# The normalising stage between the attention block and the feed-forward layer: variance for length, squares on another engine, wider passes, no fences

### What does this kernel compute?

```python
# attention block: gives attn + h + x, where h is an MLP with GELU (W1, W2)
x1 = _layernorm(x + attention(x))               # eps 1e-5, no gain: the stage that is changed
# feed-forward layer
n   = maximum(norm(x1), 1e-12)                  # length of the token over its 128 features
xn  = x1 / n * gamma * sqrt(128)
q   = xn @ wq.T                                 # scores against 2 x 8 x 32 keys, top 16 pairs
h   = gelu(xn . table_down[indices]) * softmax(scores)
out = _layernorm(x1 + sum(h * table_up[indices]))
```

### What was edited?

The length of a token is no longer summed from the squares of x2. It is taken from the variance: with v the variance of u, the squared length of x2 is 128 v / (v + eps), so xn = u gamma sqrt(128) / sqrt(128 v). One floor on v stands for the floor on the length. So the second squares, the second set of matmuls and one VectorE pass per chunk are gone, and xn is made from u. The first squares go to GpSimd, which squares chunk c-2 after it splits chunk c in the MLP's loop, and writes them over `aT`. The eight variance matmuls follow the MLP on TensorE. VectorE copies the variance of two chunks out of PSUM, and Ln, Exp and the products take 1,024 columns at a time. Both fences are gone. TensorE runs the first four hidden blocks of the first chunk between the scores of tile 0 and of tile 1, and the first copies of xn for the scores wait for the first pair of chunks alone. `LOOP_ALIGN`, a count of padding semaphore increments at the start of VectorE's program, goes from 40 to 48.

```diff
+PAIRS4 = T // L
-LOOP_ALIGN = 40
+LOOP_ALIGN = 48
...
+        len_pair = [cut(work, 1024 * n, 1024) for n in range(3)]
+        rs_pair = [cut(work, 3072 + 1024 * n, 1024) for n in range(3)]
...
# SyncE
+            sp.wait_ge(S["xn_done"], 1)
+            for t in range(AHEAD):
+                copy_xn(t, t % 2)
             sp.wait_ge(S["x2_done"], CHUNKS)
             sp.wait_ge(S["xn_done"], CHUNKS)
-            for t in range(AHEAD):
-                copy_xn(t, t % 2)
...
# GpSimd
+            def square_u(c):
+
+                need_apart(pool, S["u_done"], c + 3, passed)
+                g.tensor_tensor(chunk(aT, c), chunk(uT, c), chunk(uT, c), ALU.mult).then_inc(S["usq_ok"], 1)
+
+            for p in range(2):
+                split_a(p, p)
+            with pool.Fori(1, B) as i:
+                for p in range(2):
+                    split_a(i * 2 + p, p)
+                    square_u(i * 2 + p - 2)
+            for p in range(2):
+                square_u(CHUNKS - 2 + p)
             split_xn(0)
             split_xn(1)
-            fence(pool, STAGES)
...
# TensorE
-            fence(pe, 3)
-
-
-            with pe.Fori(0, B // 2) as i:
-                for k in range(4):
-                    pe.wait_ge(S["usq_ok"], i * 4 + k + 1)
-                    one(ps[:, k, :], mean_m[:, :], sq[k]).then_inc(S["uvar_full"], 1)
-                for k in range(4):
-                    pe.wait_ge(S["x2sq_ok"], i * 4 + k + 1)
-                    one(ps[:, 4 + k, :], ones_m[:, :], sq[k]).then_inc(S["len_full"], 1)
-            fence(pe, STAGES)
+            for c in range(CHUNKS):
+                if c == CHUNKS - 2:
+                    pe.wait_ge(S["u_done"], 2 + CHUNKS)
+                pe.wait_ge(S["usq_ok"], c + 1)
+                one(ps[:, (c + 2) % CHUNKS, :], mean_m[:, :], chunk(aT, c)).then_inc(S["uvar_full"], 1)
+            pe.wait_ge(S["var_in"], PAIRS4)
...
                     for half in range(2):
                         scores(0, 0, half)
+                    pe.wait_ge(S["xn_lo_ok"], 1)
+                    hidden_blocks(0, 0, 0, range(4))
                     pe.wait_ge(S["sim_evac"], 1)
                     for half in range(2):
                         scores(1, 1, half)
-                    hidden_values(0, (0, 1))
+                    hidden_blocks(0, 0, 0, range(4, EB))
+                    pe.wait_ge(S["xn_lo_ok"], 2)
+                    hidden_blocks(0, 1, 1, range(EB))
...
# ScalarE
+            for j in range(PAIRS4):
+                r, n = rs_pair[j % 3], len_pair[j % 3]
+                act.wait_ge(S["var_in"], j + 1)
+                need(act, S["x2_done"], 2 * (j - 2))
+                f(r, n, ACT.Ln, bias=LN_EPS).then_inc(S["uvar_ln"], 1)
+                act.wait_ge(S["uvar_ln"], j + 1)
+                f(r, r, ACT.Exp, scale=-0.5).then_inc(S["urs_done"], 1)
+                f(n, n, ACT.Ln, scale=float(E)).then_inc(S["len_ln"], 1)
+                act.wait_ge(S["len_ln"], j + 1)
+                f(n, n, ACT.Exp, scale=-0.5).then_inc(S["rlen_ok"], 1)
...
# VectorE
+            def var_in(j):
+
+                dve.wait_ge(S["uvar_full"], 2 * j + 2)
+                need(dve, S["xn_done"], 2 * (j - 2))
+                v.tensor_scalar(len_pair[j % 3], two((2 * j + 2) % CHUNKS), LEAST_LEN ** 2 * LN_EPS / E, None,
+                                ALU.max).then_inc(S["var_in"], 1)
+
+            for j in range(3):
+                var_in(j)
+            for j in range(PAIRS4):
+                pair = slice(j * L, (j + 1) * L)
+                dve.wait_ge(S["urs_done"], j + 1)
+                v.tensor_tensor(x2T[:, pair], uT[:, pair], rs_pair[j % 3], ALU.mult).then_inc(S["x2_done"], 2)
+                dve.wait_ge(S["rlen_ok"], j + 1)
+                v.scalar_tensor_tensor(out=xnT[:, pair], in0=uT[:, pair], scalar=fgain[:, 0:1], in1=len_pair[j % 3],
+                                       op0=ALU.mult, op1=ALU.mult).then_inc(S["xn_done"], 2)
+                if j + 3 < PAIRS4:
+                    var_in(j + 3)
```

More of the change, by code:

```diff
@@ L204, in program @@
         newton = sq[4]
-        rlen = sq[4:] + rs[4:]
+        len_pair = [cut(work, 1024 * n, 1024) for n in range(3)]
+        rs_pair = [cut(work, 3072 + 1024 * n, 1024) for n in range(3)]
         pk = [cut(work, 1024 * p, L) for p in range(2)]
@@ L271, in program @@
             "zvar_used", "a_done", "ax_ok", "m_full", "m_done", "u_full", "u_done",
-            "usq_ok", "uvar_full", "uvar_ln", "urs_done", "x2_done", "x2sq_ok", "len_full", "len_ok", "len_ln",
-            "rlen_ok", "xn_done",
+            "usq_ok", "uvar_full", "var_in", "uvar_ln", "urs_done", "x2_done", "len_ln", "rlen_ok", "xn_done",
             "xn_hi_ok", "xn_lo_ok", "hid_full", "hid_done",
@@ L289, in program @@
         ENGINES = 4
-        STAGES = 4
         def fence(eng, n):
@@ L415, in _, with split_a @@
                 split_att(b)
-            with pool.Fori(0, B) as i:
-                for p in range(2):
[L418 to L425, removed]
+            def split_a(c, p):
+                pool.wait_ge(S["a_done"], 4 + c + 1)
+                pool.wait_ge(S["u_done"], c + 1)
+                g.tensor_copy(a_hi[p][:, :], chunk(aT, c)).then_inc(S["a_hi_ok"], 1)
+                need_apart(pool, S["a_hi_ok"], c + 1, passed)
+                g.tensor_tensor(a_lo[p][:, :], chunk(aT, c), a_hi[p][:, :].bitcast(F32),
+                                ALU.subtract).then_inc(S["a_lo_ok"], 1)
+            def square_u(c):
[4 more added lines that the diff above has]
+            with pool.Fori(1, B) as i:
+                for p in range(2):
+                    split_a(i * 2 + p, p)
+                    square_u(i * 2 + p - 2)
+            for p in range(2):
+                square_u(CHUNKS - 2 + p)
             split_xn(0)
             split_xn(1)
-            fence(pool, STAGES)
             def split_scores(t, q):
@@ L671, in _, with hidden_blocks @@
                     mm(ps[:, p, :], centre_r[:, :], ax_lo[p], start=False, stop=True).then_inc(S["u_full"], 1)
-            fence(pe, 3)
-            with pe.Fori(0, B // 2) as i:
-                for k in range(4):
-                    pe.wait_ge(S["usq_ok"], i * 4 + k + 1)
-                    one(ps[:, k, :], mean_m[:, :], sq[k]).then_inc(S["uvar_full"], 1)
-                for k in range(4):
-                    pe.wait_ge(S["x2sq_ok"], i * 4 + k + 1)
-                    one(ps[:, 4 + k, :], ones_m[:, :], sq[k]).then_inc(S["len_full"], 1)
-            fence(pe, STAGES)
+            for c in range(CHUNKS):
[4 more added lines that the diff above has]
+            pe.wait_ge(S["var_in"], PAIRS4)
+            def hidden_blocks(grp, c, p, blocks):
+                for n in blocks:
+                    pe.wait_ge(S["hid_done"], c * EB + n + 1)
+                    bank = ps[:, HB[grp][n % len(HB[grp])], :]
+                    mm(bank, down_hi[:, n, :], xn_hi[p][:, :], start=True, stop=False)
+                    mm(bank, down_hi[:, n, :], xn_lo[p][:, :], start=False, stop=False)
+                    mm(bank, down_lo[:, n, :], xn_hi[p][:, :], start=False, stop=True).then_inc(S["hid_full"], 1)
             def hidden_values(grp, pairs):
@@ L688, in hidden_values @@
                         pe.wait_ge(S["xn_lo_ok"], c + 1)
[L689 to L694, removed]
+                        hidden_blocks(grp, c, p, range(EB))
             def scores(t, q, half):
@@ L940, in _ @@
                     f(chunk(uT, c), ps[:, p, :], ACT.Identity, bias=cbias[:, 3:4]).then_inc(S["u_done"], 1)
-            fence(act, 3)
             act.preload_act_table_set("natural_log_exp_and_others")
[L945 to L960, removed]
@@ L961, in _ @@
-            fence(act, STAGES)
+            for j in range(PAIRS4):
[8 more added lines that the diff above has]
+                f(n, n, ACT.Exp, scale=-0.5).then_inc(S["rlen_ok"], 1)
@@ L963, in hidden_values @@
             def hidden_values(grp):
                 act.preload_act_table_set("gelu_and_others")
-                with act.Fori(grp * CG, (grp + 1) * CG) as c:
+                done = 0
+                if not grp:
+                    done = 1
+                    act.wait_ge(S["xn_done"], CHUNKS)
+                    for n in range(EB):
+                        act.wait_ge(S["hid_full"], n + 1)
+                        f(hidden[:, n, 0:CH], ps[:, HB[0][n % len(HB[0])], :], ACT.Gelu).then_inc(S["hid_done"], 1)
+                        if n == 3:
+                            scores_out(1, 1)
@@ L966, in hidden_values @@
+                with act.Fori(grp * CG + done, (grp + 1) * CG) as c:
                     for n in range(EB):
@@ L1036, in _ @@
                     scores_out(0, 0)
-                    scores_out(1, 1)
                 else:
@@ L1218, in _ @@
                 assert step.n == 4
-            fence(dve, 3)
             steps3 = steps_ax + B * 4
[L1223 to L1236, removed]
+            def var_in(j):
[14 more added lines that the diff above has]
```

(1 more changed line is left out.)

### Where does the old version spend its time?

The page is one execution under the profiler, slowest core; times in us unless marked ns, Lnnn a source line. Parts: engine busy times, 40 slices in busy tenths (PEclk is TensorE's granted clock), DMA queues, the critical chain, the costliest instruction groups (busy, mean ns, idle before and its releaser), DMA issues.

```text
span 865.9 us, 19041 instructions
## 1 busy us (share of the span) xinstructions
PE 795.6 (92%) x4467; PEld 612.2 (71%) x4531; DVE 638.3 (74%) x3425; ACT 703.3 (81%) x1239; POOL 371.3 (43%) x441
## 2 busy tenths in 40 slices
PE   5896899989856899999999999988999999999997
PEld 5332555756425678888888888866788888888885
DVE  3466566872066299999999999913999999999982
ACT  3885463454596899999999999959999999999995
POOL 0100005413121365565665656613556566565552
PEclk9998999999998999999999999989999999999999
DMA  8000000000000000000000000000000000000000
GB/s 217 1 0 0 0 1 0 0 1 0 0 0 16 1 7 11 14 15 9 9 18 9 9 18 10 11 13 6 2 15 16 9 9 18 9 9 18 6 7 14
DMA packets 23192, 11.43 MB, mean 13 GB/s; under 512 B 2396, under 2 KB 23024, under 8 KB 23152
## 3 DMA queue, kind: packets, MB, share of 16 engines
q1 hardware_dynamic: 23152, 10.98, 4.6%
HBM read 4.68 MB, written 2.10 MB: 8 GB/s over the span
## 4 chain that ended last, share of the span: by engine, by line
PE 81%; ACT 8%; DVE 5%; issue 3%; DMA 1%; SPq 1%; POOL 0%; DVEq 0%; ACTq 0%; POOLq 0%
PE ps L527 25%; PE ps L524 15%; PE ps L717 11%; PE ps L723 8%; PE ps L759 6%; PE ps L668 3%; PE ps L692 2%; PE ps L693 2%; PE ps L694 2%; ACT arena L877 1%; ACT arena L881 1%; PE ps L642 1%; PE ps L644 1%; PE ps L643 1%; DVE arena L1125 1%
## 5 line engine op out<-in xcount | busy, mean ns | idle before, releaser
L527 PE MATMUL ps<-ident,arena 128*128 128x128 f32 x1933 | 294.7, 275 | 8.7 <-DMA arena<-in_x 8.4
L527 PEld LDWEIGHTS ps<-ident,arena 128*128 128x128 f32 x1933 | 243.0, 142 | 50.5 <-issue 7.8
L992 ACT ACTIVATE arena<-ps,arena 128x512 f32<-128x512 f32 x384 | 277.3, 722 | 0.9 <-PE ps L723 0.8
L985 ACT ACTIVATE arena<-ps,arena 128x512 bf16<-128x512 f32 x384 | 274.9, 716 | 1.6 <-PE ps L717 0.9
L717 PE MATMUL ps<-sel,att_lo 128*128 128x512 f32 x384 | 190.7, 497 | 1.6 <-ACT arena L992 1.2
L458 POOL TENSOR_TENSOR arena<-arena 128x512 f32<-128x512 f32 x128 | 131.8, 1052 | 104.8 <-DVE arena L1279 100.2
L1347 DVE SCALAR_TENSOR_TENSOR arena<-ps,arena 128x512 f32<-128x512 f32 x128 | 95.7, 748 | 48.8 <-PE ps L524 48.3
L467 POOL TENSOR_TENSOR arena<-arena 128x512 f32<-128x512 f32 x64 | 81.9, 1280 | 102.1 <-DVE arena L1347 102.1
L723 PE MATMUL ps<-arena,neg_ident 128*128 128x512 bf16 x320 | 122.0, 381 | 1.6 <-ACT arena L985 1.6
L717 PEld LDWEIGHTS ps<-sel,att_lo 128*128 128x128 f32 x384 | 72.9, 190 | 18.6 <-ACT arena L992 13.3
L759 PEld LDWEIGHTS ps<-up,arena 128*128 128x128 f32 x512 | 76.1, 191 | 8.3 <-DVE arena L1354 2.0
(11 more groups left out here) (185 smaller groups left out, 1395.5 us busy)
## 6 DMA issues: line engine op xcount, KB each, us to landing
arena<-in_x SPq DMA_DIRECT2D x4, 512.0 KB, 6.3
arena<-xnT SPq DMA_DIRECT2D x32, 64.0 KB, 1.9
arena<-x2T SPq DMA_DIRECT2D x32, 64.0 KB, 1.8
out<-arena SPq DMA_DIRECT2D x32, 64.0 KB, 1.6
arena<-in_table_down SPq DMA_DIRECT2D x1, 512.0 KB
arena<-in_ffn_wq SPq DMA_DIRECT2D x1, 512.0 KB, 7.2
w<-in_W SPq DMA_DIRECT2D x2, 256.0 KB, 5.5
up<-in_table_up SPq DMA_DIRECT2D x1, 512.0 KB, 6.1
```

What stands on the lines that cost most here:

```text
L527: return mm(dst, src, idn, is_transpose=True, start=start, stop=stop, skip_group_check=True)
L985: f(pen[n % 2], ps[:, n % RING, :], ACT.Relu, bias=cutb[q][:, h:h + 1], scale=-BIG).then_inc(S["a_pen"], 1)
L992: f(mexp[n % 2], ps[:, n % RING, :], ACT.Exp, bias=nbias[q][:, h:h + 1]).then_inc(S["a_exp"], 1)
```

### What were the times without the change?

| | value |
|---|---|
| time, median of 3 runs | 868.99 us (867.04 to 873.53) |
| the profiled execution's own time | 867.64 us |
| its span in the profile | 865.9 us |
| granted TensorE clock, mean | 0.982 |
| TensorE busy | 795.6 us (92%) |
| ScalarE busy | 703.3 us (81%) |
| VectorE busy | 638.3 us (74%) |
| GpSimd busy | 371.3 us (43%) |

### What happened to the run time?

Run time went down by 2.5%.

The changed kernel took 848.33 us (median of 4 runs, 847.52 to 850.09), the kernel before, with one more run beside its three, 870.67 us (867.04 to 873.53). The ratio is 0.9745, with a 95% interval of 0.9713 to 0.9778: 22.3 us less. The profiled execution took 848.89 us. Of the 26 runs of the kernel before that were taken for this result and for the experiments, 13 took 867.0 to 869.6 us and 13 took 871.2 to 873.8.

What follows compares the result with a forecast made beforehand. ScalarE's 16 wide passes were taken to bound the stage to about 252 us, with the first GELU at 254.5 and the GELUs ending at 277 instead of 294.4: 17.4 us off 868.99 gives 851.5 us, range 847 to 856.5.

Steps and rivals of the forecast that it cites:

- the variance of the first two chunks: Start of the stage after the MLP: first pair copied out by about 234.8 us, as the square root's table load ends.
- 16 passes at 1.057 us: Stage after the MLP: ScalarE bounds it with 16 passes of 1,024 columns, 16.9 us, to about 252 us.
- The way to the first GELU: From the MLP's end to the hidden values: first GELU at about 254.5 us, instead of 272.85.
- the scores copy and the table load: Before the first GELU: scores copy 0.6 us and GELU table 1.28 us, counted with the last xn product.
- The 32 GELUs with the second scores copy: First hidden values: 22.5 us allowed, with TensorE restarting at a lower clock, ending at 277 instead of 294.4 us.
- GpSimd's squares: In the MLP: GpSimd, busy for 14 of 61 us, takes eight squares unnoticed.
- The rest of the run: Tiles behind the stage run as before; the first tile's selection on VectorE hides in 22 us of hidden values.
- The way to the other side: Loop of 32 tiles: moved code and padding stall 0.7 us a tile, 22 us, giving 874 us; slower by over 1%: 0.02.

### Why was the prediction right?

I had forecast 851.5 us in a range of 847 to 856.5, by 17.4 us saved; 848.33 us came out, 22.3 us less. The direction and the mechanism held. The gain came out 4.9 us larger than forecast: 2.1 us of it lie in the stretch that the change touches, where the steps had been sized too long, and 2.8 us outside it, where I had forecast nothing.

**The main cause.** Between the MLP's last matmul and the end of the first 32 GELUs of the hidden values ("the stretch") the kernel follows a chain in which ScalarE has the most to do. That stretch fell from 63.05 to 43.53 us, 19.5 us. Of these, 11.3 us are passes that ScalarE no longer runs (busy 50.28, then 38.98 us): 16 squares of 512 columns, which took 8.7 us (four groups of about 2.18; half are no longer needed, half went to GpSimd), and 2.6 us by running Ln and Exp in 16 passes of 1,024 columns (16.3 us) rather than 32 of 512 (16 pairs at 1.18, 18.9 us). The other 8.2 us are idle time of ScalarE (12.77, then 4.55 us), and 7.3 of them lie between the last Exp and the first GELU: ScalarE was idle there for 7.4 us, 5.18 and 2.16 of them waiting for scores, and is idle for under 0.1 us now.

**The parts, measured one by one.** With the old order of scores and hidden blocks put back into the changed kernel, the stretch grew by 8.1 us, 7.8 of them idle time of ScalarE, and the time by 9.6 us (857.88 against 848.33). With the first squares back on ScalarE it grew by 4.4 us, with passes of 512 columns by 4.0 (one run each), and the length from the variance alone took 2.25 us off the kernel before. Together 18.8 of the 19.5 us. The sum is rough: about 2 us of it came where TensorE ran at its lower clock (0.9 us with the squares back, 1.3 us with the narrow passes), and the fence ahead of the stage, 1.3 us, is not in it. So no part carries the gain alone; the order behind the stage, with the fence that stood in its way, is the largest. The new order, with the fence behind the stage gone, took 6.1 us off the stretch of the kernel before (the time was 862.38 us against 869.34), and both fences put back cost the changed kernel's stretch 5.6 us in one run.

**Where the stage starts and what bounds it.** I had said that the variance of the first two chunks would be copied out 3.4 us after the MLP's last matmul, just as ScalarE's table load ends, and that 16 passes at 1.057 us would then bound the stage. The first Ln started 3.40 us after it (237.31 - 233.91); the table load had ended 0.9 us before, and ScalarE waited for VectorE's copy. From there it had no wait over 0.1 us until the last Exp. The passes start 1.02 us apart on average, as an Ln starts before the Exp ahead of it has ended, so they took 16.3 us instead of 16.9. The Trainium skill, "ScalarE: Activation LUTs", section "What ACT_TABLE_LOAD costs", has 186 ns plus 0.833 ns per column for a pass with immediate operands, of which about 93 ns overlap with the next. The trace agrees on the pass, 1.04 to 1.06 us, and on the overlap where the next pass does not need the last one's result: an Ln starts 0.96 to 0.97 us after the Exp ahead of it, but an Exp 1.07 to 1.08 us after the Ln that it reads.

**The way to the first GELU.** I had put it at 254.5 us, 23.1 us after the MLP's last matmul; it came 21.6 us after it. Of these 1.5 us, 0.9 are the Ln and Exp passes, put at 17.2 us with the rounding to 252 and measured at 16.3. The other 0.6 are what I had added for the last xn product: the scores copy and the table load took 0.58 and 1.28 us back to back, as forecast, but the product ended at 255.10 us, under the table load, which ended at 255.49. The 32 GELUs with the second scores copy took 21.9 us where I had allowed 22.5. So the stretch, forecast at 45.6 us, was 43.5: 0.9, 0.6 and 0.6 us, 2.1 in sum.

**GpSimd's squares hide in the MLP.** I had said that they go unnoticed. From the first to the last matmul of the MLP's first layer it took 53.5 us in the changed kernel, 53.4 us in the kernel before, which has no squares on GpSimd, and 52.5 us in other kernels, both with such squares and without them.

**The rest of the run, which I had taken as unchanged.** In the two profiled executions it was not: the changed kernel reached the MLP's last matmul 2.5 us later, took 2.8 us less for the second group of hidden values, and 1.0 us more for the tiles behind it; the first 16 tiles took the same (274.7 us). Neither of the first two follows the change. That the three nearly cancel, so that the forecast of nothing came out 0.7 us off, is luck. In the projections, the first 12 matmuls took 7.11 us instead of 5.41; this is TensorE's timeline in the changed kernel and, in the second fence, in the kernel before (start, duration, line, operation, idle time ahead):

```profile
24.30 7.11 PE L535 MATMUL ps<-arena,wsq 128*128 x12 [2.02 <-DVEq L294]
```

```profile
23.87 5.41 PE L524 MATMUL ps<-arena,wsq 128*128 x12 [2.02 <-DVEq L294]
```

With the squares back on ScalarE they took 5.41 us, with the old order back 6.92, though nothing before the MLP differs between those kernels but the place of the code. TensorE had been idle for 2.02 us ahead of them, and the granted clock from 20 to 30 us was 0.83 in the changed kernel and 1.00 in the kernel before. The slower projections make 1.7 of the 2.5 us. The second group's hidden values follow, before and then after, in stretches of 33 us; the columns are the stretch, its length, then PE, PEld, DVE, ACT and POOL busy (instructions), granted clock, DMA share and GB/s:

```profile
562.00:595.00 33.00, 28.80 (x126) 23.23 (x126) 2.71 (x21) 21.71 (x36) 6.75 (x9) 0.90 0.03 8
```

```profile
545.00:578.00 33.00, 26.44 (x128) 21.61 (x129) 2.73 (x21) 24.47 (x41) 6.76 (x9) 1.00 0.03 9
```

From the table load ahead of these GELUs to the one behind them it took 26.05 us before and 23.25 after. It took 26.1 us with the squares back on ScalarE and 23.2 us with the fences back, neither of which touches that part. The Trainium skill, "TensorE: Matmul & The Clock Gate", section "What's actually happening", says that the number of matmuls at the lower level differs from run to run of one kernel. These rows fit that, but they are one profile each of several kernels that are alike in this part, so they do not show it of one kernel.

**From 18.8 to 22.3 us.** The profiled executions differ by 867.64 - 848.89 = 18.75 us. That of the kernel before lay 3.0 us under its median of 870.67, and that of the changed kernel lay 0.6 us above its own: 18.75 + 3.0 + 0.6 = 22.3 us. What the profiles show of the change itself is the 19.5 us of the stretch; the remaining 3 us lie in the spread of the kernel before (867 to 874 us), and the interval is wide: a ratio of 0.9713 to 0.9778 is 19 to 25 us. Whether the change has a part in the remaining 3 us is not shown.

**The way to the other side** that I had named, loops of the 32 tiles stalling by 0.7 us a tile because the code and VectorE's padding moved, did not happen, and no run here shows such a stall: the first 16 tiles took 274.73 us before and 274.75 after. Over all the kernels measured they took 274.7 to 275.4 us with the old padding of 40 and 274.3 to 275.1 with the new one of 48, so the padding gained nothing there. Its effect elsewhere was not tried by itself.

### What carries over to other kernels?

Read a short stage between two long ones by its busiest engine: add up that engine's passes and its waits, and both must fall for the stage to get shorter. Look first at what stands between the last result of the stage and the first pass of the next: an early copy and four matmul blocks issued ahead were worth 8.1 us here, beside 8.7 us for all the squares, and a fence in between took 4.4 us of it back. Compare variants by the stretch they touch, as the whole run moved by 3 us for other reasons.

### What did the runs show that was not expected?

A part that was made shorter or taken back did not always measure its bare sum of passes. In several kernels TensorE stood idle longer than in the one that they came from, and then ran for a while at the lower of its two levels (1.2 GHz, a granted clock of 0.50): after 8.39 us of idle time eight variance matmuls took 5.47 us instead of 3.70, with the length trick alone in the kernel before. With narrow passes in the changed kernel, TensorE's wait for the first scores copy was 6.71 us and the granted clock 0.50 for the next 4 us, which cost 1.3 us in the hidden values. So these parts measured 1 to 2 us off. That the idle time brings the lower level on is read from these rows and was not tried by itself, and the idle time alone does not decide it. The first variance matmuls of the second half stood behind the same 3.59 us of idle time in the kernel before and in the one with the new order and without the fence behind the stage. They took 3.70 us in the first and 6.30 in the second:

```profile
249.61 3.70 PE L524 MATMUL ps<-arena,mean_m 128*128 128x512 f32 x8 [3.59 <-ACT arena L947]
```

```profile
249.13 6.30 PE L524 MATMUL ps<-arena,mean_m 128*128 128x512 f32 x8 [3.59 <-ACT arena L959]
```

VectorE and GpSimd held each other up in the changed kernel. The lines are VectorE's timeline of 240 to 250 us, and then GpSimd's:

```profile
240.62 1.21 DVE L1246 TENSOR_TENSOR x2T<-arena 128x1024 f32<-128x1024 f32 x1
...
244.28 1.86 DVE L1246 TENSOR_TENSOR x2T<-arena 128x1024 f32<-128x1024 f32 x1
246.06 1.63 DVE L1248 SCALAR_TENSOR_TENSOR xnT<-arena,fgain 128x1024 f32<-128x1024 f32 x1
247.70 2.21 DVE L1246 TENSOR_TENSOR x2T<-arena 128x1024 f32<-128x1024 f32 x1
```

```profile
243.79 1.27 POOL L392 TENSOR_TENSOR xn_lo<-xnT,xn_hi 128x512 fp32r<-128x512 f32 x1
245.00 1.60 POOL L390 CAST xn_hi<-xnT 128x512 fp32r<-128x512 f32 x1
246.69 2.14 POOL L392 TENSOR_TENSOR xn_lo<-xnT,xn_hi 128x512 fp32r<-128x512 f32 x1
```

The same product took 1.21 us alone and up to 2.21 us while GpSimd split xn, whose own passes went from 0.61 to 1.60 us and from 1.27 to 2.14. The ends look like turns: from 245.06 us on, passes of GpSimd and VectorE end by turns at 245.06, 246.14, 246.60, 247.69, 248.83 and 249.91 us, and each comes 0.1 to 0.2 us less than its own lone duration after the one before. That is an argument from six ends, not an experiment. The Trainium skill, "GPSIMD Engine Reference", section "1. Specifications", says that the two share their SBUF interfaces when VectorE reads two SBUF inputs, and the trace agrees, as VectorE's slow passes here read two SBUF inputs. It cost nothing here, since ScalarE set the pace and had no wait on VectorE in those microseconds.
